# Two attentions and a routed MLP on one Trainium2 core group: value sums leave PSUM through ScalarE, memsets move, and the written-out order is new

## The chip, the cores and the metric

The program runs on all eight cores of one Trainium2 chip. Four cores share one of the two sequences; nothing is exchanged between cores, so each repeats the first attention of its whole sequence and then finishes a quarter of the tokens. The metric is the device time of the slowest core in microseconds. The kernel before takes 99.69 us, the median of three runs (99.54 to 99.86).

## The reference, cut to what matters

```python
x = summaries                                   # (2, 1024, 128)
# first attention, one head of width 128, on a layer norm of x
q, k, v = h @ Wq + bq, h @ Wk + bk, h @ Wv + bv
s = q @ k.T / sqrt(128) + causal
keep only the 8 largest of each row of s; softmax over them; out @ Wo + bo
x1 = x + that
# second attention, 16 heads of width 8, on z = layernorm(x1)
h = rms(z) * n1_w
q = rms(h @ wq.T) * qn_w ; k = rms(h @ wk.T) * kn_w ; v = h @ wv.T
ao = softmax(q @ k.T / sqrt(8) + causal) @ v @ wo.T ; ao[:, :, :32] = 0
y = z + ao
# four experts, the two with the largest gate probability weighted
out = x1 + y + sum_e w_e * expert_e(rms(y) * n2_w)   # the first 32 columns of the sum are 0
```

## The kernel before

A core holds the 1024 tokens of its sequence as eight tiles of 128 (xs). Its own 256 tokens are spread over all tiles, 32 of each.

**First attention.** LayerNorm statistics (ln, agg) come from VectorE, the reciprocal root from GpSimd (root), and the normalised tile (xn, the helper `normalise`, L490) from VectorE. TensorE turns the tiles (xT), ScalarE copies them to SBUF (takeX), TensorE multiplies by the folded Wq·Wk (q), ScalarE copies (takeq), and TensorE forms the scores of a tile (scores). For each tile VectorE finds the eight largest (top, L831), marks them (choose, L837), ScalarE takes the exponential (exp, L729) with a shift from GpSimd (negm, L644), VectorE multiplies the two (select, L845), TensorE turns the product (turn) and multiplies it by the values (av), and VectorE takes the reciprocal of the sum (rden, L849), scales and adds the residual (x1, L856). The residual, xq, has first been given its bias by GpSimd (bias, L666).

**Second attention.** For each pair of tiles g: statistics (stats, z), root (zroot, GpSimd), centring (zc, the helper `centre`, L496; the pair 2 on GpSimd, the others on VectorE), then zT, takez, kq, v on TensorE and ScalarE. Keys and queries are normalised per head (rms, kn) and written as bf16 parts into padded planes (pad: hi, mid, lo, more, moreh). The constant columns of these planes are set once by the memsets called pads (four groups), and those of the value tile vg by the memset called values; all of them run on GpSimd, at the places that the order gives them. TensorE turns the planes (keyT, qT) and computes the scores twice: once by row (m, 22 units), whose row maxima VectorE takes (mr, L909) and GpSimd writes back into the planes (most), and once by key (s2, 30 steps), from which ScalarE takes the exponential (e2, L787) and TensorE accumulates the value sums (v2, L1262). A group of steps ends with a copy of its 128x256 sums from PSUM to SBUF (sums, L931, on VectorE, four of them); TensorE turns them back (back), VectorE divides (inverse, heads), and TensorE applies wo (aoT, proj).

**Experts.** Per half of the own tokens: residual and norm (x2, base, root), transpose (xfT, takeF), gate (logits, win, weights on VectorE), 15 matmuls with an activation each (hb, act), and four output matmuls (down) that VectorE scales and adds (out). Before the first activation of the experts ScalarE loads another function table (L802).

**What sets the order.** All engines walk one written-out list, SCHEDULE, and each takes the items that are its own; `kind.n@b` also names the PSUM bank b. An item is issued after those that stand ahead of it on its engine, and an engine that waits holds all that follow. A matmul item waits until the last item in its bank has been read. SIDE says which engine does an item that more than one could do (v VectorE, a ScalarE, p GpSimd). TensorE also runs plain matmuls on zeros (idle) where it would stand still.

Of the kernel before, what the change touches and what calls it, by code (L numbers as in the profile page):

```python
# [105 lines left out]
def steps():  # L106


    out = []
    for hf in range(OT):  # L110
        for quad in range(2):
            apart = (hf, quad) == (OT - 1, 1)
            for c0, c1, tiles in ([(0, P, 4 * hf + 2), (P, 2 * P, 4 * hf + 4)] if apart else [(0, 2 * P, 4 * hf + 4)]):
                for kb in range(tiles):
                    first = max(c0, max(0, kb - 4 * hf) * 2 * R)
                    out.append((hf, quad, kb, first, c1 - first, kb >= 4 * hf and first == (kb - 4 * hf) * 2 * R, kb == 0, kb == tiles - 1))
    return out
# [52 lines left out]
choose.2 bias.0 takez.0 top.3 negm.3 negm.4 scores.6@2 choose.3 vo.1@6 pads.3 av.2@4 av.3@7 turn.4@5 rden.0 negm.5 select.2 rden.1 x1.0 bias.1 x1.1  # L170
scores.7@0 zT.0@6 takeT.5 stats.0 select.3 top.4 turn.5@4 stats.1 choose.4 kq.0@7 av.4@5 av.5@6 top.5 z.0 select.4 choose.5 top.6 rden.2 zT.1@0
turn.6@1 select.5 zc.0 kq.1@0 choose.6 rden.3 x1.2 x1.3 turn.7@3 exp.6 exp.7 stats.2 stats.3 zroot.0 takekq.0 takez.1 top.7 z.1 av.6@1 takeT.6
choose.7 v.0@2 v.1@3 idle.3@2 zT.2@2 zc.1 av.7@0 kq.2@5 qT.0@6 keyT.0@1 keyT.1@5 seed.0 select.6 select.7 v.2@3 keyT.2@2 keyT.3@4 takekq.1 rms.0
m.0@5 qT.1@2 zT.3@7 rden.4 rden.5 rms.1 x1.4 x1.5 takeT.7 stats.4 stats.5 rms.2 m.1@2 m.2@0 z.2 seed.1 takeV.0 hi.0 kq.3@5 moreh.0 mid.0 takez.2
v.3@7 m.3@3 m.4@6 rms.3 rms.4 qT2.0@5 negm.6 qT2.1@1 keyT.4@2 keyT.5@0 s2.0@4 negm.7 rms.5 rms.6 hi.1 kn.0 rms.7 m.5@2 qT.2@0 takeV.1 zroot.1 s2.1@6
s2.2@0 nqk.0 m.6@4 m.7@2 mid.1 s2.3@6 zroot.2 rms.8 rms.9 v2.0@1 takekq.2 v2.1 v2.2 v2.3 m.8@5 qT.3@4 r1.0 lo.0 more.0 rden.6 r1.1 rden.7 moreh.1
takeK.0 x1.6 x1.7 stats.6 stats.7 keyT.6@0 keyT.7@7 rms.10 m.9@2 more.1 takeQ.0 rms.11 qT2.2@1 qT2.3@4 m.10@6 s2.4@0 m.11@4 s2.5@2 z.3 rms.12 m.12@6
rms.13 rms.14 s2.6@0 s2.7@2 seed.2 zc.2 zc.3 takeK.1 takeK.2 takeV.2 takeK.3 m.13@4 m.14@0 kn.1 mr.0 qT2.4@2 m.15@6 v2.4@2 v2.5 r1.2 m.16@3 takeQ.1
mr.1 mr.2 qT2.5@1 v2.6 v2.7 rms.15 more.2 s2.8@5 rms.16 m.17@0 back.0@4 mr.3 s2.9@2 m.18@5 m.19@0 s2.10@2 v2.8@7 s2.11@5 hi.2 lo.1 v2.9 takez.3
m.20@2 qT2.6@1 rms.17 rms.18 mid.2 rms.19 mr.4 mr.5 moreh.2 r1.3 moreh.3 s2.12@5 back.1@4 takekq.3 m.21@0 s2.13@2 s2.14@5 v2.10 v2.11 v2.12 takeV.3  # L180
seed.3 mr.6 more.3 takeQ2.0 takeQ2.1 s2.15@0 s2.16@5 sums.0 s2.17@3 takeK.4 takeK.5 v2.13 e2.0 takeQ.2 v2.14 v2.15 mr.7 mr.8 mr.9 mr.10 mr.11 mr.12
mr.13 mr.14 mr.15 mr.16 sums.1 mr.17 inverse.0 heads.0 mr.18 mr.19 hi.3 e2.1 e2.2 s2.18@5 s2.19@1 mid.3 e2.3 takeQ.3 y.0 y.1 zroot.3 mr.20 mr.21
inverse.1 heads.1 takeK.6 takeK.7 v2.16@0 v2.17 qT2.7@7 y.2 takeQ2.2 takeQ2.3 e2.4 e2.5 e2.6 e2.7 aoT.0@3 takeQ2.4 takeQ2.5 s2.20@4 s2.21@6 s2.22@1
sums.2 e2.8 e2.9 e2.10 e2.11 v2.18 v2.19 v2.20 takeQ2.6 s2.23@5 e2.12 e2.13 e2.14 proj.0@7 x2.0 x2.1 x2.2 base.0 e2.15 e2.16 e2.17 e2.18 s2.24@1
s2.25@3 sums.3 v2.21 e2.19 v2.22 v2.23 logits.0 logits.1 logits.2 s2.26@5 s2.27@1 takeQ2.7 v2.24 v2.25 takeA.0 e2.20 e2.21 e2.22 e2.23 e2.24
inverse.2 logits.3 logits.4 s2.28@3 inverse.3 xfT.0@7 s2.29@5 v2.26 v2.27 v2.28 v2.29 e2.25 e2.26 e2.27 gate.0@7 e2.28 heads.2 heads.3 weights.0
win.0 back.2@5 hb.0@1 hb.1@4 back.3@0 win.1 win.2 hb.2@6 hb.3@7 hb.4@3 aoT.1@1 e2.29 weights.1 hb.5@0 hb.6@2 proj.1@1 takeF.0 hb.7@6 hb.8@5 act.0
act.1 act.2 gtanh.0 hb.9@7 hb.10@3 hb.11@6 silu.0 silu.1 act.3 kn.2 hb.12@4 x2.3 hb.13@1 hb.14@5 takeA.1 act.4 act.5 act.6 act.7 down.0@3 act.8
weights.2 x2.4 weights.3 base.1 win.3 xfT.1@6 win.4 weights.4 weights.5 x2.5 glu.0 glu.1 weights.6 weights.7 weights.8 act.9 act.10 act.11 act.12
out.0 out.1 lo.2 down.1@0 down.2@1 logits.5 logits.6 logits.7 act.13 takeF.1 act.14 act.15 act.16 hb.15@4 hb.16@2 gate.1@3 hb.17@6 hb.18@4 hb.19@7  # L190
logits.8 logits.9 win.5 win.6 silu.2 out.2 weights.9 weights.10 win.7 win.8 win.9 out.3 hb.20@6 hb.21@5 weights.11 down.3@2 weights.12 weights.13
silu.3 weights.14 weights.15 weights.16 hb.22@6 hb.23@4 most.0 most.1 act.17 kn.3 weights.17 glu.2 glu.3 lower.0 hb.24@0 hb.25@1 act.18 act.19
hb.26@4 lo.3 act.20 most.2 most.3 hb.27@7 gtanh.1 act.21 act.22 act.23 hb.28@6 act.24 act.25 out.4 out.5 most.4 most.5 most.6 most.7 root.3 root.4
# [1192 lines left out]
```

## Time and profile before

| | before |
|---|---|
| median of three runs | 99.69 us (99.54 to 99.86) |
| profiled execution, its own time | 99.84 us |
| its span on the slowest core (core 6) | 98.0 us |
| the other cores | 96.9 to 97.8 us |
| busy: TensorE, VectorE, ScalarE, GpSimd | 92.4, 79.2, 65.1, 32.1 us |

The span runs from the first to the last instruction of a core; 1.84 us of the profiled time lie outside it. Times in the rows below are microseconds from the span's start. A row of the timeline gives start, length, engine, line, operation, output and input, how many instructions are merged in it, and in brackets the idle time ahead of it and what ended it.

### The profile page before, as it was taken

The numbers are of one execution on the slowest core, as the hardware profiler recorded it, in microseconds if no ns is written. First come the engines' busy times: TensorE is split into PE (matmuls) and PEld (weight loads), VectorE is DVE, ScalarE is ACT, GpSimd is POOL, SyncE is SP. The second block draws the span as 40 slices with busy tenths as digits, with TensorE's granted clock in tenths as the row PEclk, the third lists the DMA queues.
The fourth block names the chain that finished last, engine by engine and source line by source line (L and its number), as shares of the span: only waits on it lengthen the run. The fifth ranks groups of instructions, "written<-read, shape, count | busy, mean of one in ns | idle before, by whom it ended". The sixth has DMA issues, their size and how long they took to land.

```text
span 98.0 us, 3267 instructions; the slowest of 8 cores (96.9 to 98.0 us)
## 1 busy us (share of the span) xinstructions
PE 92.4 (94%) x1266; PEld 71.7 (73%) x1266; DVE 79.2 (81%) x250; ACT 65.1 (66%) x157; POOL 32.1 (33%) x98
## 2 busy tenths in 40 slices
PE   6998999989999989999999999999999999999990
PEld 6885746659589969896885765554557779999990
DVE  0269998999999997979999999999983044796981
ACT  1415486065488998898689369247888999766640
POOL 7375655367050096472733701101014020020000
PEclk9999999999999999999999999999999999999999
DMA  2979893000000000000000000000000000000010
GB/s 45 264 221 347 242 306 105 13 3 0 0 13 0 13 10 0 7 7 7 0 3 7 0 7 0 0 7 0 0 7 0 7 0 10 0 0 0 7 30 27
DMA packets 2384, 4.19 MB, mean 43 GB/s; under 512 B 320, under 2 KB 1856, under 8 KB 2368
## 3 DMA queue, kind: packets, MB, share of 16 engines
q1 hardware_dynamic: 1936, 3.64, 12.8%
q10 hardware_dynamic: 432, 0.34, 1.3%
q8 instruction: 10, 0.16, 0.7%
q14 instruction: 6, 0.05, 0.2%
HBM read 3.72 MB, written 0.13 MB: 39 GB/s over the span
## 4 chain that ended last, share of the span: by engine, by line
PE 43%; DVE 33%; POOL 7%; issue 5%; ACT 4%; DMA 4%; DVEq 1%; POOLq 0%
PE ps L1295 9%; PE ps L1262 8%; DVE mx L909 7%; PE ps L1231 6%; PE ps L1247 5%; DVE m L831 5%; DVE repl L837 5%; DVE psel L845 5%; DMA xs<-in_x 4%; PE ps L1305 4%; PE ps L1071 2%; PE ps L1208 2%; PE ps L1233 2%; DVE tmp L496 2%; DVE tmp L490 2%
## 5 line engine op out<-in xcount | busy, mean ns | idle before, releaser
L909 DVE TENSOR_REDUCE mx<-ps 128x1 f32<-128x768 f32 (+3 forms) x22 | 23.7, 1116 | 0.4 <-PE ps L1233 0.3
L787 ACT ACTIVATE pt<-ps 128x512 f32<-128x512 f32 (+3 forms) x30 | 19.1, 686 | 3.2 <-PE ps L1252 1.5
L1231 PE MATMUL ps<-kst,qst 64*64 64x512 bf16 (+1 forms) x96 | 13.5, 349 | 0.0
L1262 PE MATMUL ps<-pt,vg 128*32 128x128 f32 (+3 forms) x240 | 10.3, 299 | 0.0
L729 ACT ACTIVATE prob<-ps,negm 128x128 f32<-128x128 f32 (+7 forms) x8 | 5.8, 742 | 5.1 <-DVE repl L837 4.1
L1162 PE MATMUL ps<-xT,qT 128*128 128x512 f32 (+3 forms) x24 | 9.1, 493 | 0.0
L1177 PE MATMUL ps<-vo,pselT 128*128 128x129 f32 x72 | 9.0, 277 | 0.0
L1177 PEld LDWEIGHTS ps<-vo,pselT 128*128 128x128 f32 x72 | 8.5, 191 | 0.8 <-ACT prob L729 0.6
L1247 PEld LDWEIGHTS ps<-qst,kst 64*128 64x128 bf16 x240 | 5.4, 94 | 4.6 <-issue 1.4
L1247 PE MATMUL ps<-qst,kst 64*128 64x64 bf16 (+3 forms) x240 | 8.4, 196 | 0.2
L1233 PE MATMUL ps<-cst,identb 64*64 64x256 bf16 x64 | 8.4, 269 | 0.0
L810 ACT ACTIVATE hid<-ps 128x128 f32<-128x128 f32 x22 | 5.7, 277 | 2.3 <-PE ps L1295 2.3
L1262 PEld LDWEIGHTS ps<-pt,vg 128*32 128x32 f32 x240 | 5.9, 109 | 1.9 <-ACT qst L556 0.2
L652 POOL CAST pad<-mx 128x8 bf16<-128x8 f32 x8 | 1.7, 219 | 15.3 <-DVE mx L909 15.3
L1231 PEld LDWEIGHTS ps<-kst,qst 64*64 64x64 bf16 x96 | 4.2, 105 | 3.1 <-issue 0.5
L736 ACT COPY pselT<-ps 128x128 f32<-128x128 f32 (+7 forms) x8 | 5.0, 641 | 1.9 <-PE ps L1170 1.8
L831 DVE MAX8 m<-ps 128x8 f32<-128x128 f32 (+7 forms) x8 | 6.0, 752 | 0.0
L837 DVE MATCH_REPLACE8 repl<-m,ps 128x128 f32<-128x128 f32 (+7 forms) x8 | 6.0, 747 | 0.0
L1123 PE MATMUL ps<-idle 128*128 128x128 bf16 x48 | 4.9, 285 | 1.1 <-DVE idle L815 1.0
L845 DVE SCALAR_TENSOR_TENSOR psel<-repl,prob 128x128 f32<-128x128 f32 (+7 forms) x8 | 5.9, 744 | 0.0
L644 POOL TENSOR_SCALAR negm<-m 128x1 f32<-128x1 f32 x8 | 2.8, 352 | 9.0 <-DVE m L831 8.7
L1162 PEld LDWEIGHTS ps<-xT,qT 128*128 128x128 f32 x24 | 4.0, 193 | 2.2 <-issue 1.9
(168 smaller groups left out, 213.7 us busy)
## 6 DMA issues: line engine op xcount, KB each, us to landing
w<-in_wts SPq DMA_DIRECT2D x1, 1024.0 KB, 10.2
w<-in_wts SPq DMA_DIRECT2D x1, 962.0 KB, 7.2
xq<-in_xp SPq DMA_DIRECT2D x1, 640.0 KB, 3.6
xs<-in_x SPq DMA_DIRECT2D x2, 128.0 KB, 3.5
xs<-in_x SPq DMA_DIRECT2D x1, 256.0 KB, 5.3
cst<-in_place SPq DMA_DIRECT2D x1, 160.0 KB, 7.5
w<-in_wqkvo ACTq DMA_DIRECT2D x1, 132.0 KB, 3.7
w<-in_wqkvo ACTq DMA_DIRECT2D x1, 128.0 KB, 3.7
```

What stands on the lines that cost most here:

```text
L787: nc.scalar.activation(pt[:, n % NPT, :, :, 0:wdt], two("s2", n, 2 * CH).rearrange("p (a n q) -> p a n q", a=2, n=4)[:, :, :, 0:wdt], ACT. ...
L831: v.max(m8[:, n, :], two("scores", n, P * (n + 1))).then_inc(topped, 1)
L837: v.match_replace(out=repl[:, n % 2, 0:wdt], in_to_replace=m8[:, n, :], in_values=two("scores", n, wdt), imm_value=MARK).then_inc(chosen, 1)
L845: v.scalar_tensor_tensor(out=psel[:, n % 2, 0:wdt], in0=repl[:, n % 2, 0:wdt], scalar=MARK, in1=prob[:, n % 2, 0:wdt], op0=ALU.is_equal, o ...
L909: v.tensor_reduce(mx[:, g, p:p + np_], two("m", n, np_ * keys).rearrange("p (n k) -> p n k", n=np_), AX_X, ALU.max, negate=True).then_inc( ...
L1162: last = mm(bank[:, 0:wdt], qT[:, n * P:(n + 1) * P], xT[:, k0:k0 + wdt], start=True, stop=not diag)
L1177: last = mm(bank_of(what, n)[:, 0:D + 1], pselT[:, n % 2, kb * P:(kb + 1) * P], vo[:, kb, :], start=(kb == 0), stop=(kb == n))
L1231: last = mm(both[rr, at:at + wdt], stack(g)[rr, p + i, :], kst[rr, p + i, k0:k0 + wdt], start=True, stop=not diag)
L1233: last = mm(both[rr, at + wdt - 2 * P:at + wdt], identb[rr, rr], mask_q[rr], start=False, stop=True)
L1247: last = mm(banks[:, a, i, 0:half], kst[rr, p, kb * P:(kb + 1) * P], ql, start=(i == 0), stop=not diag, skip_group_check=True)
L1262: last = mm(bank[32 * i:32 * i + 32, :, at:at + half], vg[:, kb, 4 * quad + i, :], pt[:, n % NPT, :, i, 0:half], start=first, stop=final)
L1295: last = mm(bank_of(what, n)[:, 0:P], wt, rr, start=(q == 0), stop=(q == nr - 1))
```

## The change

Four things are changed.

1. The copies called sums go from VectorE to ScalarE (SIDE "sums": "aaaa").
2. Three of the four pads groups go to VectorE and to its very start, ahead of the wait for x; the fourth and values stay on GpSimd and run at its start too.
3. The reciprocal rden.1 (and rden.5) now carries the wait for the biased residual, which the x1 step has as well.
4. SCHEDULE is another list. The new tables GROUPS, TILES and APART hold the same order of groups as the loops that they replace, so the steps and units are the same in number and size.

The diff also brings code that no entry of SIDE selects here (xn, zc and x1 on other engines, with their tiles), which issues nothing.

```diff
 SIDE = {"xn": "vvvvvvvv",
         "zc": "vvpv",
+        "x1": "vvvvvvvv",
+        "sums": "aaaa",
+        "pads": "vvvp",
+        "values": "p",
@@ SCHEDULE (all lines replaced; its first words)
-takefold.0 ln.0 ln.1 takeX.0 idle.0@3 agg.0 pads.0 pads.1 root.0 root.1 takeq.0 fold.0@2 idle.1@1 idle.2@4 xT.0@2 ln.2 ln.3 fold.1@3 values.0 pads.2
+pads.0 pads.1 pads.2 values.0 pads.3 takefold.0 idle.0@2 idle.1@0 fold.0@4 idle.2@0 xT.0@1 takeX.0 takeX.1 ln.0 ln.1 fold.1@0 xT.1@6 agg.0 ...
@@
+        def clear_pads(eng, n):
+            for i in range(3):
+                eng.memset(plane(n, i)[:, :, MROW + 2:SLOT].bitcast(F32), 0.0).then_inc(side_signal("pads", n), 1)
+            eng.memset(plane(n, 2)[:, :, MROW:MROW + 2].bitcast(F32), 0.0).then_inc(side_signal("pads", n), 1)
+            eng.memset(keys4(n, 6, 2), 1.0).then_inc(side_signal("pads", n), 1)
+        def clear_values(eng):
+            eng.memset(vg[:, :, :, 2 * HD:32], 1.0).then_inc(side_signal("values", 0), 1)
...
+        def take_sums(eng, copy, n):
+            eng.wait_ge(v2_done, LAST_OF[n] + 1)
+            if n >= 2:
+                eng.wait_ge(back_done, n - 1)
+            copy(avs[:, n % 2].rearrange("p a q -> p (a q)"), bank_of("v2", FIRST_OF[n])[:, 0:2 * P]).then_inc(side_signal("sums", n), 1)
@@ scalar
+                elif what == "sums" and SIDE[what][n] == "a":
+                    take_sums(act, nc.scalar.copy, n)
@@ vector
+                elif what == "pads" and SIDE[what][n] == "v":
+                    clear_pads(dve, n)
@@ vector, rden
                     dve.wait_ge(av_done, n + 1)
+                    if n % 4 == 1:
+                        dve.wait_ge(bias_added, n // 4 + 1)
                     v.reciprocal(rden[:, n:n + 1], bank_of("av", n)[:, D:D + 1]).then_inc(rden_ready, 1)
@@ tensor, when the bank of a v2 step is free
-                        pe.wait_ge(sums_ready, group_of(n) + 1)
+                        wait_sides(pe, "sums", group_of(n))
```

TensorE near its start, before: turns of the first two tiles, the fold of Wv, q of block 0, then the turns of tiles 2 and 3 and the scores.

```order
L1071 MATMUL ps<-ident,tmp 128x128 x2
L1139 MATMUL ps<-w 128x128
L1140 MATMUL ps<-w 128x128
L1145 MATMUL ps<-xT,wqk 128x256
L1071 MATMUL ps<-ident,tmp 128x128 x2
L1162 MATMUL ps<-xT,qT 128x128
L1164 MATMUL ps<-maskb,identb 128x128
L1162 MATMUL ps<-xT,qT 128x256
```

The same place now (L1187 is q, L1165 the zeros, L1204 the scores):

```order
L1108 MATMUL ps<-ident,tmp 128x128 x2
L1181 MATMUL ps<-w 128x128
L1182 MATMUL ps<-w 128x128
L1108 MATMUL ps<-ident,tmp 128x128 x2
L1187 MATMUL ps<-xT,wqk 128x256
L1165 MATMUL ps<-idle 128x128 x5
L1187 MATMUL ps<-xT,wqk 128x256
L1204 MATMUL ps<-xT,qT 128x128
```

The turns of tiles 2 and 3 now stand ahead of q of block 0, and q of block 1 ahead of the first scores.

VectorE at the first x1, before:

```order
L849 RECIPROCAL rden<-ps 128x1
L845 SCALAR_TENSOR_TENSOR psel<-repl,prob 128x384
L849 RECIPROCAL rden<-ps 128x1
L856 SCALAR_TENSOR_TENSOR xs<-ps,rden,xq 128x128 x2
L860 BN_STATS st<-xs 128x6
L845 SCALAR_TENSOR_TENSOR psel<-repl,prob 128x512
L831 MAX m<-ps 128x8
```

And now (L883 is select, L896 x1, L900 stats, L869 top):

```order
L889 RECIPROCAL rden<-ps 128x1
L883 SCALAR_TENSOR_TENSOR psel<-repl,prob 128x384
L896 SCALAR_TENSOR_TENSOR xs<-ps,rden,xq 128x128
L889 RECIPROCAL rden<-ps 128x1
L883 SCALAR_TENSOR_TENSOR psel<-repl,prob 128x512
L896 SCALAR_TENSOR_TENSOR xs<-ps,rden,xq 128x128
L900 BN_STATS st<-xs 128x6
L869 MAX m<-ps 128x8
```

The first x1 now follows select.2 directly, and select.3 stands between the two x1 and ahead of the statistics.

ScalarE at the end of the second attention, before: the last exponentials, the copy of the expert input, the table load, the first activations.

```order
L787 ACTIVATE pt<-ps 128x8x64 x7
L787 ACTIVATE pt<-ps 128x8x32
L794 ACTIVATE xfT<-ps,w 128x128
L802 ACT_TABLE_LOAD
L810 ACTIVATE hid<-ps 128x128 x3
```

And now (L568 is the copy sums.3):

```order
L821 ACTIVATE pt<-ps 128x8x64 x7
L821 ACTIVATE pt<-ps 128x8x32
L828 ACTIVATE xfT<-ps,w 128x128
L568 COPY avs<-ps 128x256
L836 ACT_TABLE_LOAD
L844 ACTIVATE hid<-ps 128x128 x3
```

The last value sums are copied between the expert input and the table load.

## Rows read from the trace of the kernel before

**Rows 1.** The chain that ended last, in order of time: start, length, what.

```profile
0.72 3.56 DMA xs<-in_x
...
57.56 7.25 DVE mx L909 x7
```

**Rows 2.** Busy time by stretch: length, TensorE, its weight loads, VectorE, ScalarE, GpSimd, clock.

```profile
10.00:34.00 24.00, 23.58 (x152) 17.89 (x152) 23.54 (x68) 14.99 (x29) 9.56 (x23) 1.00 0.23 69
37.00:57.50 20.50, 20.23 (x354) 16.30 (x356) 19.13 (x48) 16.42 (x44) 10.07 (x28) 1.00 0.01 4
57.50:70.00 12.50, 12.41 (x224) 6.66 (x218) 12.37 (x18) 7.74 (x13) 1.35 (x6) 1.00 0.01 3
70.00:82.00 12.00, 12.00 (x353) 8.47 (x347) 5.02 (x15) 10.72 (x24) 1.90 (x5) 1.00 0.02 5
...
82.00:95.60 13.60, 13.60 (x120) 13.38 (x120) 11.16 (x71) 9.00 (x35) 0.61 (x1) 1.00 0.02 7
```

**Rows 3.** Timeline, 6 to 10 us, VectorE and GpSimd: xn, values, first top.

```profile
6.19 0.60 DVE L490 TENSOR_SCALAR tmp<-xs,mv,sm 128x128 f32<-128x128 f32 x2 [0.47 <-POOL sm L587]
7.17 0.95 POOL L624 MEMSET vg<- 128x1024 f32 x1
7.26 1.54 DVE L490 TENSOR_SCALAR tmp<-xs,mv,sm 128x128 f32<-128x128 f32 x2 [0.46 <-POOL sm L587]
...
8.50 0.15 POOL L621 MEMSET pad<- 128x64 bf16 x1
...
9.91 0.27 DVE L831 MAX8 m<-ps 128x8 f32<-128x128 f32 x1
```

**Rows 4.** Timeline, 7 to 10 us, TensorE and ScalarE: q, turns, first scores.

```profile
7.64 0.70 PE L1145 MATMUL ps<-xT,wqk 128*128 128x256 f32 x2
8.38 0.47 ACT L716 ACTIVATE qT<-ps,bqk 128x256 f32<-128x256 f32 x1 [0.79 <-PE ps L1145]
...
8.79 0.44 PE L1071 MATMUL ps<-ident,tmp 128*128 128x128 f32 x2 [0.45 <-DVE tmp L490]
9.07 0.39 PE L1162 MATMUL ps<-xT,qT 128*128 128x128 f32 x2
9.27 0.37 ACT L710 COPY xT<-ps 128x256 f32<-128x256 f32 x1
```

**Rows 5.** Timeline, 15 to 18 us: select.2, negm.3, exp.3, the first x1.

```profile
15.45 0.54 DVE L845 SCALAR_TENSOR_TENSOR psel<-repl,prob 128x384 f32<-128x384 f32 x1
15.53 0.50 POOL L644 TENSOR_SCALAR negm<-m 128x1 f32<-128x1 f32 x1
16.11 0.69 ACT L729 ACTIVATE prob<-ps,negm 128x512 f32<-128x512 f32 x1 [0.37 <-POOL negm L644]
16.39 0.61 DVE L856 SCALAR_TENSOR_TENSOR xs<-ps,rden,xq 128x128 f32<-128x128 f32 x2 [0.33 <-DVE rden L849]
```

**Rows 6.** Timeline, 35 to 37 us: zc.2 on GpSimd, the turn that waits.

```profile
35.11 1.80 POOL L496 TENSOR_SCALAR tmp<-xs,mv,zr 128x128 f32<-128x128 f32 x2
...
36.96 0.44 PE L1071 MATMUL ps<-ident,tmp 128*128 128x128 f32 x2 [0.53 <-POOL tmp L496]
```

**Rows 7.** The tile avs: all four sums copies, least, median and longest in ns.

```profile
L931 DVE COPY avs<-ps x4: 409/414/424, 55.3 to 82.1; 128x256 f32<-128x256 f32 x4
```

**Rows 8.** Timeline, 76 to 84 us: the end of e2 and the table load.

```profile
76.66 4.86 ACT L787 ACTIVATE pt<-ps 128x512 f32<-128x512 f32 x10
81.02 0.97 PE L1262 MATMUL ps<-pt,vg 128*32 128x128 f32 x32
...
81.80 1.28 ACT L802 ACT_TABLE_LOAD   x1
83.09 0.70 ACT L810 ACTIVATE hid<-ps 128x128 f32<-128x128 f32 x3
83.59 0.71 PE L1295 MATMUL ps<-hid,w 128*128 128x128 f32 x4
84.14 0.27 PE L1071 MATMUL ps<-ident,ao 128*128 128x128 f32 x1
```

More of the change, by code:

```diff
@@ L84 @@
 HEAD_ROWS = D + 2 * HD
-FOURS = [(2 * hf + g, quad) for hf in range(OT) for quad in range(2) for g in range(2)]
+GROUPS = [(0, 0), (0, 1), (1, 0), (1, 1)]
+TILES = [0, 1]
+APART = [(1, 1)]
+FOURS = [(2 * hf + g, quad) for hf, quad in GROUPS for g in range(2)]
 def max_units():
@@ L109, in steps @@
     out = []
[L110 to L116, printed above, removed]
+    for hf, quad in GROUPS:
+        for c0, c1, tiles in ([(0, P, 4 * hf + 2), (P, 2 * P, 4 * hf + 4)] if (hf, quad) in APART else [(0, 2 * P, 4 * hf + 4)]):
+            for kb in range(tiles):
+                first = max(c0, max(0, kb - 4 * hf) * 2 * R)
+                out.append((hf, quad, kb, first, c1 - first, kb >= 4 * hf and first == (kb - 4 * hf) * 2 * R, kb == 0, kb == tiles - 1))
     return out
 STEPS = steps()
-LAST_OF = [max(k for k, s in enumerate(STEPS) if (s[0], s[1]) == (n // 2, n % 2)) for n in range(2 * OT)]
-FIRST_OF = [min(k for k, s in enumerate(STEPS) if (s[0], s[1]) == (n // 2, n % 2)) for n in range(2 * OT)]
+LAST_OF = [max(k for k, s in enumerate(STEPS) if (s[0], s[1]) == group) for group in GROUPS]
+FIRST_OF = [min(k for k, s in enumerate(STEPS) if (s[0], s[1]) == group) for group in GROUPS]
 BLOCKS = [(0, 2), (2, 4), (4, 8)]
@@ L170 @@
[L170 to L193, printed above, removed]
@@ L300, in build @@
         zr = sb("zr", [P, 2, NT])
+        shift = sb("shift", [P, NT])
+        zshift = sb("zshift", [P, NT])
+        parts = sb("parts", [P, 2, D])
         kq = sb("kq", [P, 2, 3 * P])
@@ L615, in _ @@
                     pool.tensor_tensor(sn[:, 3, one], sn[:, 2, one], half[:, 0:1], ALU.pow).then_inc(root_ready, 1)
-                elif what == "pads":
-                    for i in range(3):
-                        pool.memset(plane(n, i)[:, :, MROW + 2:SLOT].bitcast(F32), 0.0).then_inc(pads_clear, 1)
-                    pool.memset(plane(n, 2)[:, :, MROW:MROW + 2].bitcast(F32), 0.0).then_inc(pads_clear, 1)
-                    pool.memset(keys4(n, 6, 2), 1.0).then_inc(pads_clear, 1)
-                elif what == "values":
-                    pool.memset(vg[:, :, :, 2 * HD:32], 1.0).then_inc(values_clear, 1)
                 elif what == "lower":
@@ L730, in _ @@
                                          scale=float(D) ** -0.5).then_inc(exped, 1)
+                elif what == "xn" and SIDE[what][n] == "a":
+                    normalise_act(act, n)
+                elif what == "zc" and SIDE[what][n] == "a":
+                    centre_act(act, n)
+                elif what == "scaled":
+                    act.wait_ge(rden_ready, n + 1)
+                    if n >= 2:
+                        wait_sides(act, "x1", n - 2)
+                    nc.scalar.activation(parts[:, n % 2, :], bank_of("av", n)[:, 0:D], ACT.Copy, scale=rden[:, n:n + 1]).then_inc(x1_part, 1)
+                elif what == "sums" and SIDE[what][n] == "a":
+                    take_sums(act, nc.scalar.copy, n)
                 elif what == "takeT":
@@ L826, in _ @@
                     ins.then_inc(agg_done, 1)
+                elif what == "pads" and SIDE[what][n] == "v":
+                    clear_pads(dve, n)
+                elif what == "values" and SIDE[what][n] == "v":
+                    clear_values(dve)
                 elif what == "xn" and SIDE[what][n] == "v":
@@ L1269, in _ @@
                 elif what == "aoT":
-                    pe.wait_ge(heads_ready, 2 * n + 2)
-                    turn(bank_of(what, n)[:, 0:P], ao[:, n, :]).then_inc(aoT_done, 1)
+                    pe.wait_ge(heads_ready, max(i for i, group in enumerate(GROUPS) if group[0] == TILES[n]) + 1)
+                    turn(bank_of(what, n)[:, 0:P], ao[:, TILES[n], :]).then_inc(aoT_done, 1)
                 elif what == "proj":
```

95 lines of the change are left out of this document (62 added, 33 removed).

## The prediction

> **What bounds the kernel now.** I read the views in this order: the chain that ended last, the busy time by stretch, then the timeline at the places that the change touches. The chain begins with the arrival of x (0.72 + 3.56 = 4.28 us), goes mostly through VectorE, holds seven of its maxima from 57.56 us on, and ends on TensorE [rows 1]; so the question is where each of the two rules. The stretches answer it [rows 2]. From 10 to 34 us VectorE is busy 23.54 of 24.00 us; TensorE shows 23.58 there, but its items are fed by VectorE's select and xn, and the chain runs through VectorE. Between 34 and 37 us the path goes through GpSimd: the statistics z.2 and their root, the centring zc.2 of 1.80 us, and the turn on TensorE that starts at 36.96 after 0.53 us of idleness put down to it [rows 6]. Behind that turn TensorE hardly stands still: 20.23 of 20.50, 12.41 of 12.50, 12.00 of 12.00 and 13.60 of 13.60 us [rows 2]. Its ends are modelled, so that is not proof of full use, but it says who would have to be relieved. From 57.5 to 70 us VectorE is full too (12.37 of 12.50): both engines are.
>
> Two readings follow. What is won before 37 us reaches the end only if it moves the turn at 36.96. What is taken from VectorE behind 37 us is worth at most the idle time of TensorE there, 0.27 + 0.09 = 0.36 us, because the change takes no matmul away.
>
> **The change part by part.**
>
> *Memsets at the head.* The second pair of xn takes 1.54 us where the first takes 0.60; it starts 0.09 us behind the start of values on GpSimd (0.95 us) and ends at 8.80, 0.15 us behind the end of the last pads memset at 8.65 [rows 3]. With these memsets gone from there the pair costs 0.60: 0.94 us are freed, and xn.3 ends at 7.26 + 0.60 = 7.86. The moved memsets run before x arrives at 4.28 us [rows 1]. The pads group behind values took from 8.12 to 8.65 on GpSimd, 0.53 us; three at that pace are 1.6 us. I cost them at nothing; if x came over 2 us sooner they would be in the way.
>
> The Trainium skill has a rule on this: GPSIMD Engine Reference, Specifications, says that GpSimd shares its SBUF interfaces with VectorE and that contention meets VectorE instructions in a 2-port mode or with two SBUF inputs. The stretched xn agrees with it [rows 3], and so does negm.3, which takes 0.50 us and ends with select.2, an instruction of two SBUF inputs [rows 5]. By the rule alone the memsets' move would give all of the 0.94 us; the rows that follow decide how much arrives.
>
> *What is late next.* VectorE's next work on the path is top.0 at 9.91, and until now VectorE itself was the late one. In the new order top.0 waits for this: q of block 0 stands behind the turns of tiles 2 and 3. Before, the first scores stood right behind those turns, and started 0.27 us behind the end of xn.3 (9.07 against 8.80) [rows 3, 4]. So q starts at about 7.86 + 0.27 = 8.13, takes 0.70 by its row (less when its weights are there already; I take 0.65), ends at 8.78; takeq.0 takes 0.47 and ends at about 9.29 with its start-up; the scores start at 9.35 and, top.0 follows. It cannot follow sooner than the 0.39 us of the scores' matmuls, and it followed 0.84 us behind them before, when VectorE was busy; with the mask's matmul behind the scores I take 0.49. That is 9.84, against 9.91. Of 0.94 us, 0.07 arrives here and nearly all the rest becomes idleness of VectorE. The bounds: 0.28 us later than before (0.84), and 0.94 earlier if something that I do not see lets the scores go ahead.
>
> *The first x1.* VectorE stands still 0.33 us ahead of x1.0 [rows 5]. Now x1.0 follows select.2 and not its own reciprocal directly, so this gap can close. But select.3 has been moved ahead of x1.1 and the statistics, and it needs exp.3, which starts at 16.11 when negm.3 ends and takes 0.69, so 16.80. VectorE would be at select.3 after select.2 (to 15.99), x1.0 (0.3) and rden.1 (0.1), at about 16.4: it waits 0.4 us. Before, this wait was filled by x1 and statistics. The two nearly cancel, and a small gain ahead of them is swallowed by the same wait. I take 0, with -0.3 and +0.3 as ends.
>
> *From there to the turn at 36.96.* The order moves select.4 behind choose.5 and select.5 behind zc.0, x1.2 and x1.3. VectorE's work ahead of z.2 stays the same, and it was without gaps; so z.2 stays where it is, and so does zc.2. I take 0; if a select that comes later starves TensorE or ScalarE, up to 0.5 us is lost; if the order closes what is left of idleness (24.00 - 23.54), up to 0.46 is won.
>
> *Sums on ScalarE.* Four copies of 0.41 us leave VectorE [rows 7]. On ScalarE the nearest row is a PSUM copy of the same 128x256, 0.37 us [rows 4]. sums.0 and sums.1 fall where ScalarE has room, 7.74 busy of 12.50 [rows 2]. VectorE wins 0.82 us of maxima there, but TensorE is full: the 0.36 us of idleness is the cap, and I take half of it, -0.2. sums.2 falls among the exponentials, where ScalarE runs ten in 4.86 us without a gap [rows 8] and 10.72 of 12.00 in all; it costs between 0 and 0.37, and I take 0.1, as TensorE was the later of the two.
>
> *The table load.* This is the edit that worries me. sums.3 needs the last v2 step, which ends at 81.02 + 0.97 = 81.99 [rows 8]. Before, the table load started at 81.80, right behind the copy of the expert input. Now sums.3 stands between them: 82.05 to 82.42, so the load ends at 83.70 and not 83.08, and all first activations come 0.62 us later. The second-layer matmul that needs two of them started at 83.59, close behind them; in the new order the turn of 0.27 us that stood at 84.14 goes ahead of it, which fills part. 0.62 - 0.27 = 0.35 us of new idleness on TensorE, which is full to the end. Bounds: 0, if ScalarE's later slack and other matmuls cover it, and 0.62.
>
> On the load the Trainium skill (ScalarE: Activation LUTs, What ACT_TABLE_LOAD costs) says about 1283 ns and then a drain of about 1380 ns. The trace agrees with the first (1.28 us) and not with the second: the first activation stands at 83.09, 0.01 us behind the load's end [rows 8]. By the page the moved load would leave the first activations where they are relative to it all the same, so the delay is 0.62 us either way.
>
> **The sum**, against the profiled execution: 99.84 - 0.07 + 0 + 0 - 0.2 + 0.1 + 0.35 = 100.02 us. That execution lies 0.15 us above the median of the runs, so 99.87; the bounds of the head and middle reach further down than up, and I put the forecast at **99.8 us**, no change that can be measured. What this kernel's measurement can tell from no change is about 0.3%, 0.3 us.
>
> **The rivals.**
>
> *The head's gain goes through (faster).* For it: VectorE is gapless from 10 to 34 us, so any start that is earlier should shift all. Against it: the first scores need takeq.0, and exp.3 holds select.3. If top.0 could start at once, or the idleness behind it were filled, 0.94 us would go: 99.69 - 0.94 + 0.25 (the tail as above) = 99.0 us.
>
> *VectorE rules from 57.5 to 70 us (faster).* If TensorE's full row is only its modelled ends, the two sums of 0.41 us taken from VectorE there shorten the run by up to 0.82, less the tail's 0.35 and 0.1: 99.69 - 0.82 + 0.45 = 99.3 us.
>
> *The table load behind sums.3 (slower).* One mechanism: a copy that waits for the last value sum holds back the load. Its price is 0.62 us, plus up to 0.37 by which sums.2 delays the last exponentials: 99.69 + 0.99 - 0.27 = 100.4 us. It decides when nothing earlier is won and TensorE has no other matmul to do at 83.6 us. For it: the second-layer matmul stands directly behind the activations it needs. Against it: TensorE has one turn more to do first, and ScalarE is busy only 9.00 of 13.60 us afterwards.
>
> *The change doesn't do what it says.* The hoisted wait: the wait for the biased residual is now on rden.1 (the second reciprocal), but x1.0 stands ahead of rden.1 and has its own. So it hoists nothing for the first x1; worth 0 either way, and inside the forecast.
>
> **How the numbers follow.** No measurable change, 0.37. The two faster rivals together 0.35: the head's 0.2, VectorE's 0.15. The slower rival 0.28: the table load 0.2, and 0.08 for a select that comes too late between 17 and 33 us. The range that leaves out no more than 2 in 10 reaches from just below the head's case, 98.9, to the table load's, 100.4; the likeliest case's own range is 99.4 to 100.1.
>
> **What would show it.** Right: xn.2 and xn.3 in about 0.60 us, top.0 still at about 9.8 us (x at 4.28; with another arrival of x, 5.5 us behind it), an idle VectorE of some 0.8 us ahead of it; the turn that waits for zc.2 within 0.3 us of 36.96; the table load starting 0.6 us later behind the turn than before, and TensorE with an idle piece of some 0.3 us ahead of the first second-layer matmul. Wrong: top.0 less than 5.1 us behind x; the stretch from the turn of zc.2 to the end, 58.7 us before (36.96 to 95.6), shorter than 58.2 us, which would mean that TensorE was not the bound; or a select that holds TensorE for more than 0.5 us between 20 and 33 us.

## The result and the profile after

The changed kernel takes 100.37 us, the median of six runs (100.20 to 100.44); the kernel before, on the same chip, 99.64 (99.54 to 99.86). The ratio of the runs is 1.0058, 95% interval 1.0035 to 1.0081: slower by 0.58 us by this ratio, by 0.73 us by the two medians. The forecast was 99.8 us with a range of 98.9 to 100.4. The range holds the time, with 0.03 us to spare; the likeliest case, no measurable change, did not come, and the slower side had been given only 0.28. In a second state of the chip, which only one run of a changed kernel below met (110.52 us, e2), the cores of one die show a lower granted clock; such runs are left out.

The profiled execution took 100.44 us, its span was 98.6 us on core 4 (before: 98.0 on core 6), the other cores' 97.7 to 98.4.

The busy time by stretch, core 4 (columns as in [rows 2]):

```profile
10.00:34.00 24.00, 23.04 (x146) 17.25 (x145) 23.30 (x68) 14.36 (x27) 7.51 (x18) 1.00 0.29 89
...
37.00:57.50 20.50, 20.02 (x342) 15.93 (x344) 18.96 (x47) 16.90 (x46) 10.35 (x28) 1.00 0.02 4
57.50:70.00 12.50, 12.44 (x228) 7.07 (x226) 12.15 (x18) 7.57 (x14) 1.36 (x6) 1.00 0.01 3
70.00:82.00 12.00, 12.00 (x355) 8.28 (x350) 4.44 (x12) 11.16 (x23) 1.91 (x5) 1.00 0.02 4
82.00:96.20 14.20, 14.13 (x122) 13.44 (x120) 10.62 (x71) 9.32 (x36) 0.56 (x1) 1.00 0.02 7
```

They look like [rows 2]: nothing stands out but the last stretch, which must be 0.6 us longer to hold the same work. Busy shares are too coarse here. Landmarks do better: the same instruction in both traces, its start counted from the first statistic on x (so that a late or early x drops out), the median over the eight cores. The differences between neighbouring landmarks:

| stretch | before | after | difference |
|---|---|---|---|
| first statistic to top.0 | 5.60 | 5.53 | -0.07 |
| to top.7 | 16.77 | 16.70 | -0.07 |
| to the first v2 matmul | 27.21 | 27.57 | +0.36 |
| to the last eight steps' final group of v2 (v2.26) | 27.16 | 27.02 | -0.14 |
| to the first second-layer matmul (hb.4) | 2.56 | 3.22 | +0.66 |
| to TensorE's last matmul | 11.77 | 11.69 | -0.08 |
| sum | 91.07 | 91.73 | +0.66 |

Where x comes early (under about 3.9 us), some cores lose up to 0.7 us at top.0 or on the way to top.7. On the others these differences repeat within 0.03 us from core to core (0.07 us in the stretch to the first v2 matmul), in every kernel of this study, so a stretch can be read where the whole run (0.2 us of scatter) can't. The largest entry is where the prediction's slower rival had put it. The timeline there, changed kernel, core 4:

```profile
81.04 0.97 PE L1304 MATMUL ps<-pt,vg 128*32 128x128 f32 x32
...
82.08 0.37 ACT L568 COPY avs<-ps 128x256 f32<-128x256 f32 x1 [0.21 <-PE ps L1304]
...
82.47 1.28 ACT L836 ACT_TABLE_LOAD   x1
...
82.50 0.44 PE L1108 MATMUL ps<-ident,avs 128*128 128x128 f32 x2
...
83.00 0.97 PEld L1337 LDWEIGHTS ps<-xfT,w 128*128 128x128 f32 x8 [0.30 <-DVE ao L979]
83.00 1.16 PE L1337 MATMUL ps<-xfT,w 128*128 128x128 f32 x8
...
83.76 0.61 ACT L844 ACTIVATE hid<-ps 128x128 f32<-128x128 f32 x3
...
84.00 0.27 PE L1108 MATMUL ps<-ident,ao 128*128 128x128 f32 x1
...
84.26 0.97 PEld L1337 LDWEIGHTS ps<-hid,w 128*128 128x128 f32 x8 [0.23 <-ACT hid L844]
```

The table load stands 0.67 us later than in [rows 8] (82.47 against 81.80, with the last v2 group at 81.04 against 81.02), and TensorE waits twice: ahead of hb.0 for VectorE, and ahead of hb.4 for an activation. The first of these the prediction did not have; hb.0 starts 1.96 us behind v2.26, and started 1.40 us behind it in the kernel before (core 6):

```profile
82.42 0.61 PE L1295 MATMUL ps<-xfT,w 128*128 128x128 f32 x4
```

So the theory of the table load got a rival: the list behind the last v2 step is slower by itself, whichever engine copies sums.3.

### The profile page after: what moved, and what is told of

The parts are those of the page before. It is cut to its first block, busy times and chain, and to the rows that moved or that the text cites. A ratio compares the mean times of both kernels' runs of the same rounds, so it can differ in the third digit from the quotient of the medians.

```text
span 98.6 us, 3269 instructions; the slowest of 8 cores (97.7 to 98.6 us)
## 1 busy us (share of the span) xinstructions
PE 92.8 (94%) x1266; PEld 72.0 (73%) x1266; DVE 78.3 (79%) x261; ACT 65.5 (66%) x161; POOL 30.1 (31%) x83
## 2 busy tenths in 40 slices
DMA packets 2384, 4.19 MB, mean 43 GB/s; under 512 B 320, under 2 KB 1856, under 8 KB 2368
## 4 chain that ended last, share of the span: by engine, by line
PE 49%; DVE 19%; POOL 11%; issue 10%; ACT 4%; DMA 3%; DVEq 0%; POOLq 0%; ACTq 0%
PE ps L1273 10%; PE ps L1304 9%; PE ps L1337 9%; PE ps L1289 6%; PE ps L1347 4%; DMA xs<-in_x 3%; DVE m L869 3%; PE ps L1275 3%; DVE psel L883 3%; POOL sm L599 2%; PE ps L1108 2%; DVE tmp L477 2%; POOL tmp L477 2%; PE ps L1115 2%; PE ps L1250 2%
## 5 line engine op out<-in xcount | busy, mean ns | idle before, releaser
L1204 PE MATMUL ps<-xT,qT 128*128 128x512 f32 (+3 forms) x24 | 9.2, 496 | 0.0
L869 DVE MAX8 m<-ps 128x8 f32<-128x128 f32 (+7 forms) x8 | 6.1, 756 | 0.8 <-PE ps L1206 0.8
L883 DVE SCALAR_TENSOR_TENSOR psel<-repl,prob 128x128 f32<-128x128 f32 (+7 forms) x8 | 6.0, 746 | 0.5 <-ACT prob L751 0.5
L1165 PE MATMUL ps<-idle 128*128 128x128 bf16 x48 | 5.2, 295 | 1.0 <-DVE idle L849 1.0
L1212 PE MATMUL ps<-xq,psel 128*128 128x128 f32 x36 | 5.3, 278 | 0.5 <-DVE psel L883 0.5
L1165 PEld LDWEIGHTS ps<-idle 128*128 128x128 bf16 x48 | 4.8, 143 | 1.1 <-DVE idle L849 1.0
```

Of the source, the lines that this page charges most:

```text
L869: v.max(m8[:, n, :], two("scores", n, P * (n + 1))).then_inc(topped, 1)
L883: v.scalar_tensor_tensor(out=psel[:, n % 2, 0:wdt], in0=repl[:, n % 2, 0:wdt], scalar=MARK, in1=prob[:, n % 2, 0:wdt], op0=ALU.is_equal, o ...
L1165: mm(bank_of(what, n)[:, 0:P], idle[:], idle[:], start=True, stop=True)
L1204: last = mm(bank[:, 0:wdt], qT[:, n * P:(n + 1) * P], xT[:, k0:k0 + wdt], start=True, stop=not diag)
```

## The experiments

The twelve were timed in four sets, each beside the kernel before (99.6 to 99.8 us each time); kernels of different sets are best compared by their ratios to it. Five of them keep the list of before and move only memsets and copies; they are marked "list of before". Stretches are those of the table above.

**e1. sums.3 back on VectorE.**

```diff
-        "sums": "aaaa",
+        "sums": "aaav",
 SCHEDULE, VectorE: ... x2.2 +sums.3 inverse.2 logits.0 ...
```

> The changed kernel with its last value-sum copy (sums.3) back on VectorE, ahead of inverse.2; the other three stay on ScalarE. Table-load theory (the whole loss comes from sums.3 standing ahead of ScalarE's table load): the load starts about 0.6 us sooner and the time goes back by 0.5 to 0.6 us, ratio to the kernel before 1.000. Rival, two causes together (TensorE's own order behind the last value sums, back.2, gate, back.3, hb.0 in the bank of back.2, costs as much as the load): hb.0 still waits for heads.2 until about 83.0 us and hb.4 stands behind the turn aoT.1, so only 0.1 to 0.2 us come back, ratio 1.004. Third, the loss arises elsewhere: no difference from the changed kernel, ratio 1.006.

100.21 us, ratio 1.0056 (1.0038 to 1.0074). The load starts 0.1 us ahead of the end of v2 again, but v2.26 to hb.4 still takes 3.07 us. Core 5, last v2 group at 81.08:

```profile
81.92 1.28 ACT L836 ACT_TABLE_LOAD   x1
...
83.04 1.16 PE L1337 MATMUL ps<-xfT,w 128*128 128x128 f32 x8
...
83.57 0.72 ACT L844 ACTIVATE hid<-ps 128x128 f32<-128x128 f32 x3 [0.36 <-PE ps L1337]
```

The first activation now waits for hb.0 and not for the load. In the changed kernel it starts directly behind the load's end (83.76 behind 82.47 + 1.28), so there the load ends last, but by little: with it out of the way hb.4 comes only 0.15 us sooner and the stretch behind hb.4 is 0.03 us shorter, too little for the time to show.

**e2. TensorE's order as before, sums.3 on ScalarE. e3. Both.**

```diff
-back.2@1 gate.0@4 back.3@3 hb.0@1 hb.1@7 hb.2@2 hb.3@4 aoT.1@0 hb.4@5
+back.2@1 gate.0@4 hb.0@7 hb.1@2 back.3@3 hb.2@1 hb.3@4 hb.4@5 aoT.1@0
```

> The changed kernel with TensorE's order behind the last value sums as it was before: hb.0 (bank 7) and hb.1 (bank 2) ahead of back.3, hb.4 ahead of aoT.1; sums.3 stays on ScalarE, ahead of the table load. Table-load theory: hb.4 needs two activations, which start at 83.76 us as now, so hb.4 starts at about 84.2 us and at most 0.1 us comes back; ratio 1.005. Two causes: hb.0 starts at about 82.4 us and not at 83.0, but hb.4 is held by the activations; 0.1 to 0.2 us come back, ratio 1.004. Order alone is the cause: ratio 1.000.

> Both edits on the changed kernel: sums.3 back on VectorE and TensorE's order behind the last value sums as before. Two causes together: hb.0 at about 82.4 us, first activations at about 83.1, hb.4 at about 83.6, all 0.6 us come back; ratio to the kernel before 1.000 (99.7 us). Table load alone: the same 0.6 us, but e1 shows them as well. Loss elsewhere: ratio stays at 1.005 or 1.006.

e2 100.80 us (median of five runs), 1.011 (1.0076 to 1.0144), slower than the changed kernel; e3 100.35 us, 1.0064 (1.0038 to 1.0089). The expected figure of e3 was 1.000, so the two causes in that form do not hold; v2.26 to hb.4 takes 2.88 us in e3. Its trace (core 4) says why:

```profile
81.88 0.69 PE L1337 MATMUL ps<-xfT,w 128*128 128x128 f32 x4
...
82.95 0.11 DVE L1013 TENSOR_SCALAR gl<-ps 128x4 f32<-128x4 f32 x1
...
83.12 0.30 PEld L1337 LDWEIGHTS ps<-xfT,w 128*128 128x128 f32 x2 [0.29 <-DVE gl L1013]
```

hb.0 now starts 1.32 us behind v2.26, as early as before; but hb.3 stands in bank 4, where gate.0 was, and VectorE reads that bank last in logits.1, which this list puts behind inverse.3. The five matmul items are only half of the order: each also carries the bank it was given, and with it a reader on VectorE. And hb.4 ahead of aoT.1 costs 0.34 us later in e2 (hb.4 to the last matmul 12.03 us against 11.69) and 0.27 in e3 (11.93 against 11.66 in e1).

**e5. The whole tail of before.** The list of the changed kernel up to v2.29 (TensorE), e2.29 (ScalarE) and x2.2 (VectorE), from there on the list of before with its banks, and sums.3 on VectorE.

> The changed kernel up to its last value sum; from there on (TensorE behind v2.29, ScalarE behind e2.29, VectorE behind x2.2) the order and the banks of the kernel before, sums.3 on VectorE again. Runs so far: sums.3 back on VectorE alone wins 0.1 us, TensorE's order of five items alone nothing. Theory now: the loss of 0.6 us sits in the list behind the last value sum as a whole, where first-layer matmuls were given banks (1 and 4) whose last readers on VectorE (heads.2, logits.1) come late; then the stretch from the start of the last eight v2 steps' final group to TensorE's last matmul falls from 14.9 back to 14.3 us and the ratio to the kernel before to about 1.001. Rival: the loss comes in before 81 us, ratio stays at 1.006.

99.79 us, 1.0004 (0.9986 to 1.0022): the loss is back, as far as the time can tell. Core 6:

```profile
82.04 0.43 DVE L568 COPY avs<-ps 128x256 f32<-128x256 f32 x1 [1.75 <-PE ps L1304]
82.15 0.42 PE L1108 MATMUL ps<-ident,avs 128*128 128x128 f32 x2
82.39 0.15 DVE L1011 TENSOR_SCALAR gl<-ps 128x4 f32<-128x4 f32 x1
82.40 0.61 PE L1337 MATMUL ps<-xfT,w 128*128 128x128 f32 x4
82.45 0.15 DVE L1013 TENSOR_SCALAR gl<-ps 128x4 f32<-128x4 f32 x1
...
83.64 0.71 PE L1337 MATMUL ps<-hid,w 128*128 128x128 f32 x4
```

Both logits reads of the gate's bank are done at 82.6, nobody waits for them, and hb.4 follows v2.26 by 2.64 us. The rest of the changed list is still in e5, and so are sums.0 to sums.2 on ScalarE: by the table the changed list up to 81 us, with its head, nets to +0.08 us. e5 undoes the load's delay, the order and the banks together; what each item of the list costs by itself it does not show.

**e6. The table load by itself (list of before, memsets moved).** On top of e4 below:

```diff
 SIDE: "sums": "vvva"
 SCHEDULE, ScalarE: ... takeF.0 +sums.3 act.0 ...
```

> The kernel before with its memsets moved (ratio 0.9955 when it ran alone), and in addition sums.3 on ScalarE, between the copy of the expert input and the table load; all else in the order of before. It prices the table load alone. Table-load theory: the load ends 0.6 us later, the first second-layer matmul (hb.4, directly behind hb.3) waits for it and the end comes 0.5 to 0.6 us later, ratio 1.001. Rival, the load is covered: ScalarE's slack takes it, 0 to 0.2 us, ratio 0.9955 to 0.9975.

99.69 us, 0.9996 (0.9981 to 1.0010), against 0.9955 for e4. Core 6:

```profile
81.18 0.37 ACT L568 COPY avs<-ps 128x256 f32<-128x256 f32 x1 [0.29 <-PE ps L1304]
...
81.57 1.28 ACT L836 ACT_TABLE_LOAD   x1
...
82.86 0.62 ACT L844 ACTIVATE hid<-ps 128x128 f32<-128x128 f32 x3
...
83.36 0.71 PE L1337 MATMUL ps<-hid,w 128*128 128x128 f32 x4 [0.55 <-ACT hid L844]
```

v2.26 to hb.4 is 3.22 us against 2.56: 0.66 us, where the prediction had 0.62; 0.20 of it is not seen in the time, because e4 loses 0.20 at its end that e6 doesn't (below). So the copy ahead of the load costs 0.66 us where all else is ready, and 0.15 where the list is as late by itself. The two causes don't add: the list alone makes the stretch 3.07 us (e1), the load alone 3.22 us (e6), both together 3.22 us.

**e4. Only the memsets (list of before).**

```diff
+pads.0 pads.1 pads.2 (VectorE)  values.0 pads.3 (GpSimd)   at the head
 takefold.0 ln.0 ln.1 takeX.0 idle.0@3 agg.0 root.0 ...
```

> The kernel before with nothing changed but the memsets: three of the pads groups at the head of VectorE, ahead of the wait for x, the fourth and values first on GpSimd; order of all else and all sums on VectorE as before (the hoisted wait of rden.1 is in it too). The prediction's reason for the lost head gain (q of block 0 was put behind the turns of tiles 2 and 3): here it is not, so the scores start 0.27 us behind xn.3, 0.9 us sooner, and top.0 with them; if VectorE's chain then carries it to the end, the time falls by 0.6 to 0.9 us (ratio 0.991 to 0.994). Rival, a later wait (exp.3 behind negm.3, or the first x1) swallows it: top.0 comes sooner, the turn of zc.2 stays at 36.96 us, ratio 1.000. Second rival: top.0 needs something else (scores behind takeq.0) and does not come sooner at all, ratio 1.000.

99.21 us, 0.9955 (0.9930 to 0.9981): faster than before by 0.45 us. On core 2:

```profile
7.35 0.70 PE L1187 MATMUL ps<-xT,wqk 128*128 128x256 f32 x2
...
8.09 0.47 ACT L738 ACTIVATE qT<-ps,bqk 128x256 f32<-128x256 f32 x1 [0.79 <-PE ps L1187]
...
8.62 0.49 PE L1204 MATMUL ps<-xT,qT 128*128 128x128 f32 x2 [0.35 <-ACT qT L738]
...
9.20 0.30 DVE L869 MAX8 m<-ps 128x8 f32<-128x128 f32 x1 [0.44 <-PE ps L1206]
```

Of the 0.94 us that xn gets back, 0.42 arrives at top.0 (5.18 us behind x on an undisturbed core, 5.60 before): then the scores wait for takeq.0 and no longer for xn.3. Another 0.26 comes on the way to top.7 (16.51 against 16.77), since the gap of 0.33 us ahead of x1.0 [rows 5] is gone too. All of it reaches v2.26. Then 0.20 is lost again behind hb.4 (11.97 against 11.77).

**e7. q of block 0 first. e10. And the first scores ahead of q of block 1.**

```diff
-xT.0@1 fold.1@0 xT.1@6 q.0@1 idle.3@7 q.1@6 scores.0@1 scores.1@7
+xT.0@1 fold.1@0 q.0@1 xT.1@6 idle.3@7 q.1@6 scores.0@1 scores.1@7     (e7)
+xT.0@1 fold.1@0 q.0@1 xT.1@6 idle.3@7 scores.0@1 scores.1@7 q.1@6     (e10)
```

> The changed kernel with q of block 0 ahead of the turns of tiles 2 and 3 on TensorE, and its copy ahead of theirs on ScalarE, as before. The prediction's reason for the lost head gain: top.0 then comes 5.2 us behind x and not 5.5 (as in the kernel before with moved memsets), and 0.3 to 0.6 us reach the end, ratio 1.000 to 1.003. Rival: a later wait of the new order (exp.3 behind negm.3 ahead of select.3) swallows it, ratio 1.006.

100.68 us, 1.0092 (1.0076 to 1.0108): a miss, slower than the changed kernel by 0.3. Core 2:

```profile
8.15 0.47 ACT L738 ACTIVATE qT<-ps,bqk 128x256 f32<-128x256 f32 x1 [0.79 <-PE ps L1187]
...
8.52 0.36 ACT L732 COPY xT<-ps 128x256 f32<-128x256 f32 x1
...
8.94 0.70 PE L1187 MATMUL ps<-xT,wqk 128*128 128x256 f32 x2 [0.33 <-ACT xT L732]
9.47 0.38 PE L1204 MATMUL ps<-xT,qT 128*128 128x128 f32 x2
```

q of block 1 still stood ahead of the first scores, and now its own input was copied later. The prediction's order rows show q of block 1 ahead of the scores, and its reasoning did not use that.

> The changed kernel with TensorE's head as before in two respects: q of block 0 ahead of the turns of tiles 2 and 3, and q of block 1 behind the first two score items (in e7 it stayed ahead of them); ScalarE copies q of block 0 ahead of the turns. Theory: scores.0 no longer stands behind q of block 1, top.0 comes 5.2 us behind x and not 5.5 (e7: 5.9), and as VectorE has no idle time behind it 0.3 us or more reach the turn of zc.2 and the end: ratio 1.001 to 1.003. Rival: exp.3 ahead of select.3 swallows it, ratio 1.006.

100.37 us, 1.0057 (1.0036 to 1.0077). top.0 comes at 5.18 as in e4, as expected; the time doesn't move. On the way to top.7 0.16 us is lost again (16.86 against 16.70), and not at the wait that the prediction had named: counted from x, VectorE finds itself 0.35 us sooner at top.0 than in the changed kernel, 0.22 at select.2 and 0.19 at rden.1, and waits as long ahead of select.3 (0.51 against 0.52). Which instruction loses it was not singled out. Core 2, x at 3.95:

```profile
15.12 0.34 DVE L896 SCALAR_TENSOR_TENSOR xs<-ps,rden,xq 128x128 f32<-128x128 f32 x1
15.38 0.16 DVE L889 RECIPROCAL rden<-ps 128x1 f32<-128x1 f32 x1
16.05 0.69 DVE L883 SCALAR_TENSOR_TENSOR psel<-repl,prob 128x512 f32<-128x512 f32 x1 [0.51 <-ACT prob L751]
```

In e4 (core 2, x at 4.01) select.3 starts at 16.14, no sooner behind x, but without a gap: x1.1 and the first statistics are done by then, and top.7 comes 0.35 us sooner than in e10. So the wait ahead of select.3 does not swallow the head's gain, but it is idle time that the list of before fills. Of the 0.35 us some 0.15 is left at the end (sum of the stretches 91.58 against 91.73), less than the time can tell from nothing.

**e8. sums.0 to sums.2 back on VectorE** (ahead of mr.7, mr.15 and x2.0; sums.3 stays on ScalarE).

> The changed kernel with sums.0, sums.1 and sums.2 back on VectorE (ahead of mr.7, mr.15 and x2.0), sums.3 on ScalarE as now. Theory: TensorE is the bound from 37 to 81 us, so the place of these copies changes nothing: within 0.1 us, ratio 1.006. Rival of the prediction (VectorE rules from 57.5 to 70 us): 0.4 to 0.8 us slower, ratio 1.010 to 1.014.

100.66 us, 1.0093 (1.0074 to 1.0111). First to last v2 takes 27.40 us against 27.02. Core 0:

```profile
63.68 0.41 DVE L568 COPY avs<-ps 128x256 f32<-128x256 f32 x1
64.01 2.68 DVE L949 TENSOR_REDUCE mx<-ps 128x1 f32<-128x768 f32 x3
64.15 0.14 PEld L1273 LDWEIGHTS ps<-kst,qst 64*64 64x64 bf16 x4 [0.30 <-DVE avs L568]
```

**e9. sums.0 to sums.2 on ScalarE, list of before with memsets moved** (behind e2.3, takeQ2.5 and e2.18).

> The kernel before with its memsets moved (0.9955 alone), and sums.0, sums.1 and sums.2 on ScalarE (behind e2.3, takeQ2.5 and e2.18); sums.3 stays on VectorE, the table load where it was. Theory from e8 (VectorE's maxima from 54 to 65 us hold TensorE's banks, so a copy taken from there is worth up to 0.4 us): the stretch from the first to the last group of v2, 27.15 us, becomes 26.8 to 27.0 and the ratio 0.992 to 0.994. Rival (in the order of before TensorE alone is the bound there): 0.9955, unchanged.

99.37 us, 0.9951 (0.9928 to 0.9974): no gain on e4, where up to 0.4 us was expected. First to last v2 is 27.50 us against 27.16 in e4, and all of it arises at one matmul, qT2.7, which this list puts in the bank of sums.2. Core 5:

```profile
74.81 0.38 ACT L568 COPY avs<-ps 128x256 f32<-128x256 f32 x1
75.06 0.63 ACT L821 ACTIVATE pt<-ps 128x512 f32<-128x512 f32 x1
75.24 0.20 PEld L1115 LDWEIGHTS ps<-identb,pad 64*64 64x64 bf16 x8 [0.54 <-ACT avs L568]
```

e8 and e9 are mirror images. In either list, the copies cost 0.34 us (e9) or 0.38 us (e8) on the engine for which the list was not made, and nearly all of it arises at the matmul that takes over the copied bank: m.16 in bank 2 in e8, qT2.7 in bank 7 in e9. VectorE being full from 54 to 65 us is not what decides: in e9 it stood idle 0.43 us ahead of a maximum and TensorE's times up to that matmul were those of e4.

**e11. Only sums.0 and sums.1 on ScalarE. e12. Two pads groups on each engine. (List of before.)**

> The kernel before with its memsets moved (0.9955 alone), and only sums.0 and sums.1 on ScalarE; sums.2 is on VectorE again, because in e9 its copy on ScalarE held the transpose qT2.7, which takes over its bank, by 0.34 us. Theory: TensorE is the bound of that stretch, so the two copies are worth nothing there (first to last group of v2 27.15 us as in e4); VectorE has two instructions fewer, and the 0.26 us for which it stood ahead of an output sum at 91.4 us in e4, put down to nothing but issue, is gone as in e9: ratio 0.993 (99.0 us). Rival: the two copies on ScalarE delay a bank as well, 0.9955 to 0.999.

> As the kernel before with moved memsets, but two pads groups on VectorE and two on GpSimd, all at the head: VectorE has five instructions fewer, nothing else on it is changed. If the 0.26 us on VectorE ahead of an output sum at 91.4 us hangs on how many instructions stand ahead of it, it is gone and the ratio is 0.993; GpSimd's own head gets 0.7 us longer and ends at about 4.5 us, where the first root starts at 4.4 us or later, so 0 to 0.1 us are lost there. Rival: the wait has another cause and stays, 0.9955.

99.10 us, 0.9944 (0.9925 to 0.9963), and 99.02 us, 0.9938 (0.9913 to 0.9962). First to last v2 is 27.16 in both, as in e4: relief of VectorE worth 0.00. hb.4 to the last matmul is 11.77 in both, 11.97 in e4. The idle time in question, in e4 on core 2:

```profile
91.14 0.17 DVE L1045 TENSOR_SCALAR gl<-gl 128x4 f32<-128x4 f32 x1
91.58 0.32 DVE L1099 SCALAR_TENSOR_TENSOR xo<-ps,gl,xo 128x96 f32<-128x96 f32 x1 [0.26 <-issue]
```

and in e12 on core 2:

```profile
91.01 0.17 DVE L1045 TENSOR_SCALAR gl<-gl 128x4 f32<-128x4 f32 x1
91.08 0.32 DVE L1099 SCALAR_TENSOR_TENSOR xo<-ps,gl,xo 128x96 f32<-128x96 f32 x1
```

e12 differs from e4 on VectorE by five memsets 90 us earlier, and the gap is gone. The stretches give both 0.2 us; in the time that is at the edge of what can be told (0.9938 and 0.9944 against 0.9955, with intervals that overlap). e12 is the fastest kernel here: 99.02 us, 0.62 us under the kernel before, and some 1.2 us under the changed one by the ratios.

## Why the prediction came out as it did

*The memsets at the head, -0.07: right, by the chain that it gave.* xn.2 and xn.3 take 0.60 us, q 7.97, takeq.0 8.62, scores 9.18, top.0 9.72, with x 0.11 us earlier than before; forecast for x at 4.28 were 8.13, 8.82, 9.35 and 9.84. VectorE idles 0.78 us ahead of top.0:

```profile
7.15 0.60 DVE L471 TENSOR_SCALAR tmp<-xs,mv,sm 128x128 f32<-128x128 f32 x2 [0.46 <-POOL sm L599]
...
9.72 0.30 DVE L869 MAX8 m<-ps 128x8 f32<-128x128 f32 x1 [0.78 <-PE ps L1206]
```

The scores start at 9.18, behind takeq.0, whose copy ends at 9.09, as forecast. What the prediction did not see is who is next in line: with q of block 0 moved alone, q of block 1 ahead of the scores makes top.0 later still (5.88 us behind x, e7), and only both moves bring 5.18 (e10). The rival of 99.0 us ("the head's gain goes through") is true of the memsets and false of the list: with the list of before they bring 0.45 us, up to 0.62 (e4, e12).

*The first x1, 0: right.* The gap ahead of x1.0 closed, and select.3 waits 0.52 us for exp.3 (forecast 0.4). The hoisted wait was not tried by itself; x1.0 stands ahead of it in the list, and VectorE waits the same 0.51 us in e10.

*From there to the turn of zc.2, 0 (-0.46 to +0.5): the term that missed most, though inside its bounds.* From the first x1 on nothing was won, and top.7 to the first v2 is 0.36 us longer: 0.22 up to that turn, 0.13 behind it. "VectorE's work stays the same, so z.2 stays where it is" was argued from the amount of work, not from what the waits make of it. That the turn stood at 36.99 against 36.96 looked like a hit; it hid an x that came 0.11 us earlier and a top.7 that was 0.14 ahead. All kernels with the changed list have 27.54 to 27.57 us here, all with the list of before 27.21: it is the list. Which item was not singled out, so the cause of these 0.36 us stays open. (From the turn to the end the kernel before takes 95.6 - 36.96 = 58.64 us; the prediction wrote 58.7, and nothing hangs on it.)

*Sums on ScalarE, -0.2 and +0.1: net -0.14 in the stretch, with the wrong mechanism.* The forecast sold VectorE's time and capped it by TensorE's idle time. In the list of before VectorE's time is worth nothing there (e11: 27.16 us with and without the two copies), and what counts in both lists is when the copied bank is free again (e8, e9). That refutes the rival "VectorE rules from 57.5 to 70 us" for the list of before; in the changed list e8 alone would have seemed to bear it out, and there only the wait at m.16 speaks against it. What in the new list brings the 0.14 us was not singled out.

*The table load, +0.35 (0 to 0.62): right mechanism, too small a size.* v2.26 to hb.4 grew by 0.66 us, and 0.08 came back behind it: 0.58. e6 shows that the price of the mechanism was right (0.66 against 0.62). The deduction was 0.27 us for the turn put ahead of hb.4. The turn does run in the wait (84.00, 0.27 us), and in the changed list its place is worth 0.34 us (e2); but against the kernel before only 0.08 us is seen behind hb.4 (11.69 against 11.77), so other items of the new list there lose the rest. And e1 shows that in this list taking the load's delay away gives back only 0.15 of the 0.66 us. What is missing in the sum is the list behind the last value sum, which alone is late by 0.51 us (3.07 against 2.56). By the waits in the traces these items hold it: back.3 ahead of hb.0, hb.0 in the bank of back.2, hb.3 in the bank of the gate, and inverse.2 and inverse.3 ahead of logits.1 on VectorE; e3 undoes the first two and runs into the others, and only e5 undoes all. The prediction read the order of three rows on ScalarE there and none on TensorE or VectorE. So 100.4 us, the rival's figure and the end of the range, was close to the time partly by luck: its mechanism is at work and ends last, but undoing it alone gives nothing that the time can show (e1), and its sum had no term for the list or for the 0.36 us ahead of the first v2 matmul.

With the measured terms: 99.84 - 0.07 - 0.07 + 0.36 - 0.14 + 0.66 - 0.08 = 100.50 us, against 100.44 of the profiled execution. All the named signs of being right came (xn in 0.60 us, top.0 5.53 us behind x, the turn at 36.99, the load 0.66 us later, an idle piece of 0.23 us ahead of hb.4), and yet the likeliest case, no change, was wrong: none of the signs looked at hb.0 or counted the turn from top.7.

## What to carry to other kernels

Where a written-out list also deals out PSUM banks, a matmul's place is its order plus its bank, and the bank's last reader may stand anywhere on another engine: follow that reader for every matmul behind a sync point, before counting what an engine has to do. When two changes meet in one stretch, undo each alone and both together in the true order; either alone may hide the other, as the table load and the banks did. And compare landmarks from the arrival of the input, stretch by stretch: a position in the span that agrees may be two errors that cancel.
